# Scan kernel of an audio tower: three drives made on TensorE, a rewritten follower stage, and 124-row transfers in two pieces

## The chip, the cores and the metric

The kernel runs on one core of one Trainium2 chip. The metric is device time in microseconds for one execution of the whole program. The kernel before took 3965.47 us (median of three runs, 3963.53 to 3965.67). The profile shows one further execution of the same program.

## What is computed

The input is 64 sequences of 256 steps with 128 channels. Six stages follow one another, each on the layer norm of what stands so far, and all but the first add their result to it.

```
h = tokenizer(x)                    # conv over 9 steps, 128 -> 64, cosine scale and gate; 248 steps remain
h = h + mamba_block(norm(h))
h = h + mlp_with_4_experts(norm(h)) # top 2 of 4, and a shared one
h = h + attention(norm(h))          # 8 heads
h = h + moe(norm(h))                # top 2 of 8
```

The change is in the mamba block. Its recurrence runs over 248 steps t, for 256 channels and 16 states:

```
dt = softplus(...) ; u = silu(conv(...)) ; B, C = 16 rates each per step
h[t, d, s] = exp(dt[t, d] * A[d, s]) * h[t-1, d, s] + (dt[t, d] * u[t, d]) * B[t, s]
y[t, d]    = sum over s of C[t, s] * h[t, d, s]  + D[d] * u[t, d]
mamba_out  = (y * silu(z)) @ out_proj_w.T          # 256 -> 64
out1 = layernorm(x + mamba_out) ; f = relu(out1 @ w1 + b1) @ w2 + b2       # 64 -> 256 -> 64
result = layernorm(out1 + f)
```

All of it is float32.

## The kernel before

Each stage is a block of its own, with a hand-written list of instructions per engine. Semaphores order the engines among each other, and within an engine the order is that of the code. By the first and last transfers and instructions of the stages, the profiled execution spends 0 to 236 us in the tokenizer, 236 to 576 in the projections ahead of the recurrence ("min" in the names), 576 to 2196 in the recurrence ("scan"), 2196 to 2431 in the stage behind it ("mout": residual, layer norm, feed-forward, layer norm), and the remaining 1534 us in the experts, the attention and the last mixture, which the change touches only through a renamed helper.

Sequences are worked on in pairs, 32 of them; a pair has 2 x 248 = 496 columns. The 256 channels lie in two halves of 128 partitions. A sequence of 248 steps is also cut in two pieces of 124 (`HALF`) where steps lie on partitions, and this is why many transfers have 124 rows.

**Scan.** For each pair and each of 16 states a "drive" (dt times u, times the B row) is made, one for both halves (128 x 992). VectorE then runs two scan instructions of 128 x 496 (line 954), which take the decay from PSUM and the drive from SBUF. `POOL_DRIVES = (5, 10, 15)` names the states whose drives GpSimd makes (line 996); VectorE makes the other thirteen (line 937), each one state ahead of its use. GpSimd weighs every state with its C row (`weigh`, line 1006) into `part`, a ring of four tiles, and once per pair multiplies dt by u. TensorE adds each weighed state into `y_ps` with an identity matmul (`add_up`, line 840). At the head of a pair it waits for the gate of the pair before, starts `y_ps` anew with the D term (line 863) and projects the gated result with eight products of 64 columns (`project`, line 851). ScalarE makes the decays with an exponential (`feed`, line 893), one state after the other, just as VectorE frees the PSUM tile; it also copies dt*u to PSUM (`keep_dtu`, line 885) and the projected result to SBUF (`keep_out`). VectorE gates the pair before behind state 2 of the pair at hand, in two instructions (`gate`, line 961). SyncE asks for one rate tile (B and C rows of a state, broadcast to 128 partitions, a ring of eight) after each weighing, and behind five of them, once the gate is done, for the next pair's inputs (`load`, line 787, three planes of two halves) and for the store of the result.

**The stage behind.** Sixteen jobs of two pairs go through a software pipeline (`pipeline(eng, jobs, slots, steps)`: each step is given with its lag in jobs, and the steps are issued in the order of the list), with two buffers of each tile. A job loads three tiles of 124 rows (248 KB each) and stores four of 62 KB. The chain of a job goes: x1 = mix + xn, centring, squares on ScalarE, variance on VectorE, power on GpSimd, scaling on VectorE, four transposes on TensorE (line 1143), one eviction with gain and shift, eight products of 248 columns (line 1122) with weights padded by zeros for either sequence, four relus, sixteen pairs of 64-column products (line 1131), then VectorE adds the residual that GpSimd prepared in two passes, and the second norm follows.

**Tokenizer.** Its last step stores two tiles of 124 rows per job (line 257), and the next stage's first load is line 529.

## Time and profile before

| | us |
|---|---|
| median of three runs | 3965.47 |
| lowest and highest | 3963.53, 3965.67 |
| the profiled execution's own time | 3967.64 |
| its span, from first to last instruction | 3965.5 |
| TensorE busy in the span | 3148.5 (79%) |
| VectorE | 2933.7 (74%) |
| GpSimd | 2246.8 (57%) |
| ScalarE | 1679.5 (42%) |
| mean granted clock of TensorE | 0.90 of full |

The busy shares of the whole span say little, as the stages have different limits: the scan alone is 41% of the time. The costliest groups of instructions are GpSimd's weighings (1158.4 us), TensorE's add-ups (963.9 us) and VectorE's scans behind its own drives (929.7 us); all three run side by side in the same stage. In the names PE is TensorE, PEld its weight loads, DVE is VectorE, ACT is ScalarE, POOL is GpSimd, SP is SyncE, and a q behind an engine's name is its queue of issued transfers. PEclk is the clock granted to TensorE as a share of full speed.

### The profile page before, as it was taken

The page shows a single profiled execution, that of the slowest core. Times are in us where ns is not written, and L with a number is a line of the kernel's source. Part 1 is how long each engine was busy: PE and PEld are TensorE (multiplying, and loading weights), DVE is VectorE, ACT ScalarE, POOL GpSimd, SP SyncE. Part 2 cuts the span into 40 slices and gives each one's busy share as a digit, 9 for nine tenths or more (in the row PEclk, how much of TensorE's full clock was granted, in tenths as well). Part 3 has the DMA queues.
Part 4 walks back from the last instruction along what each step waited for, and adds up shares of the span by engine and source line. Part 5 has one row for each costly group of instructions (what it writes and reads, how often), then busy time and mean ns, then how long its engine had stood idle before and what let it go on. Part 6 is the DMA issues. An engine that isn't in the chain of part 4 may idle for free. (4 is left out here: it accounts for less than half of the span.)

```text
span 3965.5 us, 62288 instructions
## 1 busy us (share of the span) xinstructions
PE 3148.5 (79%) x17010; PEld 1801.2 (45%) x17010; DVE 2933.7 (74%) x4105; ACT 1679.5 (42%) x3130; POOL 2246.8 (57%) x1359
## 2 busy tenths in 40 slices
PE   8969966677777777777777585699898995799999
PEld 4545532233233233333233475466576775455555
DVE  2459969999999999999999577444454337455655
ACT  2247754444444444444444233344343333334443
POOL 2237769888888988998998575222211003122222
PEclk9979979999999998998998776799998995899999
DMA  2224455555555555555554222010100111333332
GB/s 84 70 100 173 179 198 188 194 197 197 195 195 191 199 196 190 200 197 188 201 196 163 62 82 63 23 26 24 30 26 19 35 35 49 83 73 74 74 73 56
DMA packets 203459, 475.61 MB, mean 120 GB/s; under 512 B 52232, under 2 KB 119160, under 8 KB 195192
## 3 DMA queue, kind: packets, MB, share of 16 engines
q1 hardware_dynamic: 203384, 474.69, 36.8%
q8 instruction: 38, 0.62, 0.1%
q14 instruction: 37, 0.30, 0.0%
HBM read 390.79 MB, written 79.74 MB: 119 GB/s over the span
## 5 line engine op out<-in xcount | busy, mean ns | idle before, releaser
L1006 POOL TENSOR_TENSOR scan.part<-scan.state,scan.bc 128x992 f32<-128x992 f32 x512 | 1158.4, 2287 | 167.4 <-DVE scan.state L954 91.9
L840 PE MATMUL scan.y_ps<-scan.part,keep.ident 128*128 128x496 f32 x2048 | 963.9, 607 | 273.2 <-POOL scan.part L1006 273.1
L893 ACT ACTIVATE scan.decay_ps<-scan.ins,scan.a_neg 128x494 f32<-128x494 f32 x1024 | 689.9, 676 | 870.0 <-DVE scan.state L954 870.0
L954 DVE TENSOR_TENSOR_SCAN scan.state<-scan.decay_ps,scan.drive 128x496 f32<-128x496 f32 x832 | 929.7, 1166 | 0.0
L840 PEld LDWEIGHTS scan.y_ps<-scan.part,keep.ident 128*128 128x128 f32 x2048 | 369.2, 194 | 845.8 <-POOL scan.part L1006 533.1
L937 DVE TENSOR_TENSOR scan.drive<-scan.dtu_ps,scan.bc 128x992 f32<-128x992 f32 x416 | 483.6, 1163 | 7.2 <-ACT scan.dtu_ps L885 7.2
L2449 POOL TENSOR_TENSOR moe2.accT<-moe2.accT,moe2.wy 128x256 f32<-128x256 f32 x217 | 157.2, 724 | 443.5 <-DVE moe2.wy L2416 443.5
L2405 DVE TENSOR_SCALAR moe2.hid<-moe2.hid_ps,moe2.b 128x256 f32<-128x256 f32 x496 | 217.2, 480 | 190.1 <-PE moe2.hid_ps L2322 190.1
L2373 ACT ACTIVATE moe2.hid<-moe2.hid_ps,moe2.b 128x256 f32<-128x256 f32 x496 | 207.8, 470 | 342.5 <-PE moe2.hid_ps L2322 342.5
L2322 PE MATMUL moe2.hid_ps<-moe2.now,moe2.w 64*128 64x256 f32 x1984 | 283.8, 405 | 6.6 <-ACT moe2.now L2386 6.6
L863 PE MATMUL scan.y_ps<-scan.ins,scan.d_diag 128*128 128x496 f32 x128 | 115.7, 1058 | 215.1 <-DVE scan.gated L961 190.8
L2333 PE MATMUL moe2.y_ps<-moe2.hid,moe2.w 128*64 128x256 f32 x1984 | 270.1, 393 | 8.7 <-DVE moe2.hid L2405 8.7
L2322 PEld LDWEIGHTS moe2.hid_ps<-moe2.now,moe2.w 64*128 64x128 f32 x1984 | 172.6, 187 | 105.3 <-issue 90.3
L996 POOL TENSOR_TENSOR scan.pdrive<-scan.dtu,scan.bc 128x992 f32<-128x992 f32 x96 | 219.7, 2288 | 0.0
L954 DVE TENSOR_TENSOR_SCAN scan.state<-scan.decay_ps,scan.pdrive 128x496 f32<-128x496 f32 x192 | 216.6, 1168 | 0.0
L2333 PEld LDWEIGHTS moe2.y_ps<-moe2.hid,moe2.w 128*64 128x64 f32 x1984 | 120.9, 136 | 127.9 <-issue 91.7
L1743 ACT ACTIVATE moe1.a_sb<-moe1.a_ps,moe1.b 128x256 f32<-128x256 f32 x248 | 104.0, 470 | 152.4 <-PE moe1.a_ps L1683 152.4
L863 PEld LDWEIGHTS scan.y_ps<-scan.ins,scan.d_diag 128*128 128x128 f32 x128 | 37.3, 321 | 272.7 <-issue 265.4
L2211 POOL TENSOR_TENSOR attend.oldb<-attend.old,attend.bo 128x256 f32<-128x256 f32 x31 | 22.5, 726 | 237.4 <-DMA attend.old<-h 237.4
L560 PE MATMUL min.xs_ps<-min.x,min.taps 64*128 64x248 f32 x1024 | 134.2, 418 | 24.7 <-DVE min.half_b L650 17.5
L304 PE MATMUL tok.feat_ps<-tok.xt,tok.w 128*64 128x496 f32 x576 | 141.0, 648 | 11.5 <-DMA tok.xt<-xT 11.5
L675 DVE SCALAR_TENSOR_TENSOR min.kept<-min.tu,min.conv 128x496 f32<-128x496 f32 x64 | 124.5, 1985 | 23.8 <-ACT min.tu L606 23.3
(276 smaller groups left out, 5028.2 us busy)
## 6 DMA issues: line engine op xcount, KB each, us to landing
scan.bc<-rates SPq DMA_DIRECT2D x512, 496.0 KB, 4.2
scan.ins<-spill SPq DMA_DIRECT2D x32, 1488.0 KB, 8.0
spill<-min.kept SPq DMA_DIRECT2D x32, 992.0 KB
moe2.gates<-spread SPq DMA_DIRECT2D x62, 512.0 KB, 6.2
spill<-min.steps SPq DMA_DIRECT2D x32, 496.0 KB, 2.7
tok.xt<-xT SPq DMA_DIRECT2D x16, 512.0 KB, 9.6
tokens<-tok.h SPq DMA_DIRECT2D x16, 248.0 KB
tokens<-tok.xn SPq DMA_DIRECT2D x16, 248.0 KB
```

Of the source, the lines that this page charges most:

```text
L840: last = pe.matmul(y_ps[k][:, 0:PAIR], ident[:, :], part[n % DEPTH][:, k, :], start=False, stop=(n == STATES - 1))
L863: pe.matmul(y_ps[k][:, 0:PAIR], d_diag[k][:, :], ins[s][:, U, k, :], start=True, stop=False)
L893: act.activation(decay[k][:, :, 1:L], dt[:, :, 1:L], ACT.Exp, scale=a_neg[:, k, n:n + 1]).then_inc(decay_ready, 1)
L937: dve.tensor_tensor(drive[n % DEPTH][:, :, :], dtu_ps[:, :, 0:PAIR], over_tiles(bc[n % RING][:, 0, :], KH), ALU.mult).then_inc(driven, 1)
L954: dve.tensor_tensor_scan(state[n % DEPTH][:, k, :], decay_ps[k][:, 0:PAIR], source[:, k, :], 0.0, ALU.mult, ALU.add).then_inc(scanned, 1)
L996: pool.tensor_tensor(pdrive[at % 2][:, :, :], dtu[s][:, :, :], over_tiles(bc[n % RING][:, 0, :], KH), ALU.mult).then_inc(pool_driven, 1)
L1006: pool.tensor_tensor(part[n % DEPTH][:, :, :], state[n % DEPTH][:, :, :], over_tiles(bc[n % RING][:, 1, :], KH), ALU.mult).then_inc(parted, 1)
L2322: last = pe.matmul(hid_ps[e % 2][a][:, k * COLS:(k + 1) * COLS], w1[rows[a], at:at + P], now[s][rows[a], :], start=True, stop=True, skip_g ...
L2333: last = pe.matmul(y_ps[e % 2][a * D:(a + 1) * D, 0:COLS], w2[:, e, k, :], hid[e % 2][k][:, a, :], start=(k == 0), stop=(k == KE - 1))
L2373: last = act.activation(hid[e % 2][k][:, 0, :], hid_ps[e % 2][0][:, k * COLS:(k + 1) * COLS], ACT.Relu, bias=b1[:, e, k:k + 1])
L2405: last = dve.tensor_scalar(hid[e % 2][k][:, 1, :], hid_ps[e % 2][1][:, k * COLS:(k + 1) * COLS], b1[:, e, k:k + 1], 0.0, ALU.add, ALU.max)
L2449: pool.tensor_tensor(accT[s][:, :], accT[s][:, :], wy[(s + e) % 2][:, :], ALU.add).then_inc(added, 1)
```

## The change

In the scan, `PE_DRIVES = (8, 11, 14)` names three states whose drives TensorE now makes, and GpSimd's three become states 5, 7 and 15, so that VectorE makes ten. For a drive on TensorE, dt*u of a pair is transposed at the end of the pair before (`turn`, eight transposes, `shared_ps`) and kept in SBUF by ScalarE (`keep_turned`, `dtuT`). The B row of the state is loaded as a column (`load_columns`, six transfers of 448 or 48 single elements per pair), and ScalarE scales the identity with it (`lay`, four activations per state, `diag`). A drive is then eight products of 124 columns (`make_drive` of TensorE), which leave it in `shared_ps`, from where the scan instruction reads it. The decays of these three states go to a tile in SBUF, `decay_sb`, so that they can be made ahead. For these states only the C row of the rate tile is loaded. The projection writes to the same PSUM tile as drives and transposes, `shared_ps`, and stands ahead of the D term now. The gate becomes one instruction of 128 x 992.

In the stage behind, buffers of the inputs are four deep, the lags run from 0 to 7, and GpSimd makes x1. The first layer has four products of 496 columns, with the weights of the two sequences in the two halves of the rows. The residual goes into the second layer's accumulation as a product of the shifted, transposed tile `o1bT` with the identity. The norms' inverse root is a square root on ScalarE and a reciprocal on VectorE where it was a power on GpSimd.

Every transfer of 124 rows in the tokenizer's store, the scan's store and the stage behind is made as two, of 112 and of 12 rows (`move_rows`). The helper `dve_variance` is split in two, of which the old users call both halves.

```diff
+    def act_root(self, act, s, k):
+        n = self.rows
+        act.wait_ge(self.var_ready, k)
+        act.activation(self.veps[s][0:n, :], self.var[s][0:n, :], ACT.Sqrt, bias=self.minus_half[0:n, 0:1],
+                       scale=self.gain / D).then_inc(self.veps_ready, 1)
...
+    def dve_rstd(self, dve, s, k):
+        n = self.rows
+        dve.wait_ge(self.veps_ready, k)
+        dve.reciprocal(self.rstd[s][0:n, :], self.veps[s][0:n, :]).then_inc(self.rstd_ready, 1)
...
+EVEN_ROWS = HALF // 16 * 16
+PIECES = (slice(0, EVEN_ROWS), slice(EVEN_ROWS, HALF))
+MOVED = 16 * len(PIECES)
+def move_rows(eng, out, source, done, **how):
+    for rows in PIECES:
+        eng.dma_start(out[rows], source[rows], **how).then_inc(done, 16)
...
-    POOL_DRIVES = (5, 10, 15)
+    POOL_DRIVES = (5, 7, 15)
+    PE_DRIVES = (8, 11, 14)
+    BLOCKS = PAIR // HALF
...
+    LAID_BEHIND = {0: 0, 1: 1, 9: 2}
+    BEHIND = {1: 8, 6: 11, 9: 14}
...
+                def load_columns(t, s):
+                    for j, n in enumerate(PE_DRIVES):
+                        move_rows(sp, bT[s][:, j, :],
+                                  rates[bass.ds(number(t, s), 1), n, 0, :].rearrange("a (q t) -> t (a q)", t=HALF),
+                                  bT_in[s], allow_slow_non_contiguous=True)
...
+                    if n in PE_DRIVES:
+                        sp.dma_start(bc[n % RING][:, 1, :],
+                                     rates[bass.ds(number(t, s), 1), n, 1, :].broadcast_to([P, PAIR])
+                                     ).then_inc(bc_in[n % RING], 16)
+                        return
...
+                            load_columns(*job_after(t, s))
...
-                    pe.wait_ge(out_kept, number(t, s))
+                    if not is_job(t, s, PAIRS - 1):
+                        pe.wait_ge(turned_kept, (number(t, s) + 2) * KH)
...
+                def turn(t, s, k):
+                    pe.wait_ge(dtu_ready, number(t, s) + 1)
+                    if not is_job(t, s, 0):
+                        pe.wait_ge(scanned, ((number(t, s) - 1) * STATES + PE_DRIVES[-1]) * KH + KH + k + 1)
+                    for q in range(BLOCKS):
+                        last = pe.transpose(shared_ps[0:HALF, k, q * P:(q + 1) * P],
+                                            dtu[s][:, k, q * HALF:(q + 1) * HALF], ident[:, :])
+                    last.then_inc(turned, 1)
+                def make_drive(t, s, n):
+                    j = PE_DRIVES.index(n)
+                    pe.wait_ge(laid, (number(t, s) * NPE + j + 1) * BLOCKS)
+                    if j == 0:
+                        pe.wait_ge(turned_kept, (number(t, s) + 1) * KH)
+                        pe.wait_ge(out_kept, number(t, s))
+                    else:
+                        pe.wait_ge(scanned, (number(t, s) * STATES + PE_DRIVES[j - 1] + 1) * KH + KH)
+                    pe.sem_inc(seen, 1)
+                    for k in halves:
+                        for q in range(BLOCKS):
+                            last = pe.matmul(shared_ps[:, k, q * HALF:(q + 1) * HALF], dtuT[0:HALF, k, q, :],
+                                             diag[j][0:HALF, q, :], start=True, stop=True)
+                        last.then_inc(pe_driven, 1)
...
+                        project(*job_before(t, s))
...
+                        if n in BEHIND:
+                            make_drive(t, s, BEHIND[n])
+                    if not is_job(t, s, PAIRS - 1):
+                        for k in halves:
+                            turn(*job_after(t, s), k)
...
                 def feed(t, s, n):
 
-                    count = number(t, s) * STATES + n
+                    if n in PE_DRIVES:
+                        j = PE_DRIVES.index(n)
+                        before = number(t, s) * STATES + PE_DRIVES[j - 1] - (STATES if j == 0 else 0)
+                        if j == 0 and is_job(t, s, 0):
+                            before = -1
+                    else:
+                        before = number(t, s) * STATES + n - (2 if n - 1 in PE_DRIVES else 1)
                     for k in halves:
                         dt = ins[s][:, DT, k, :].rearrange("p (b t) -> p b t", b=2)
-                        act.wait_ge(scanned, count * KH + k - KH + 1 + KH)
-                        act.activation(decay[k][:, :, 1:L], dt[:, :, 1:L], ACT.Exp,
+                        act.wait_ge(scanned, (before + 1) * KH + k + 1)
+                        act.activation((kept_decay if n in PE_DRIVES else decay)[k][:, :, 1:L], dt[:, :, 1:L], ACT.Exp,
+                def keep_turned(t, s, k):
+                    act.wait_ge(turned, number(t, s) * KH + k + 1)
+                    act.activation(dtuT[0:HALF, k, :, :], shared_ps[0:HALF, k, :].rearrange("t (q c) -> t q c", q=BLOCKS),
+                                   ACT.Copy).then_inc(turned_kept, 1)
+                def lay(t, s, j):
+                    act.wait_ge(bT_in[s], (t + 1) * MOVED * NPE)
+                    if not is_job(t, s, 0):
+                        act.wait_ge(pe_driven, ((number(t, s) - 1) * NPE + j + 1) * KH)
+                    for q in range(BLOCKS):
+                        act.activation(diag[j][0:HALF, q, :], ident[0:HALF, 0:HALF], ACT.Copy,
+                                       scale=bT[s][0:HALF, j, q:q + 1]).then_inc(laid, 1)
...
+                        if n in LAID_BEHIND:
+                            lay(t, s, LAID_BEHIND[n])
+                        if n == EARLY and not is_job(t, s, 0):
+                            for k in halves:
+                                keep_turned(t, s, k)
+                        if n == EARLY + 2 and not is_job(t, s, 0):
...
+                    dve.tensor_tensor(gated[:, :, :], ins[s][:, SZ, :, :], y_ps[:, :, 0:PAIR],
+                                      ALU.mult).then_inc(gated_ready, 1)
...
+        AT_ONCE, DEEP = 2, 4
...
+                run(sp, [(0, load_x), (2, load_h1), (7, store)])
...
+                def first_layer(t, s):
+                    pe.wait_ge(o1T_ready, job(t, s) + 1)
+                    wait_job(pe, hid_ready, t, s, 1, per=UNITS)
+                    pe.sem_inc(seen, 1)
+                    for k in halves:
+                        for b in seqs:
+                            feats = slice(b * D, (b + 1) * D)
+                            pe.matmul(hid_ps[b][k][:, 0:COLS_JOB], w1[feats, k * P:(k + 1) * P], o1T[s % 2][feats, :],
+                                      start=True, stop=True, skip_group_check=True).then_inc(hid_done, 1)
+                def second_layer(t, s):
+                    pe.wait_ge(o1bT_ready, job(t, s) + 1)
+                    pe.wait_ge(hid_ready, (job(t, s) + 1) * UNITS)
+                    wait_job(pe, norm2.centred, t, s, 2)
+                    pe.sem_inc(seen, 1)
+                    for q in range(TILES // 2):
+                        pe.matmul(f_ps[s % 2][0:HALF, q * P:(q + 1) * P], o1bT[s][:, q * HALF:(q + 1) * HALF],
+                                  ident[:, :], start=True, stop=False, skip_group_check=True)
+                        for b in seqs:
                             for k in halves:
+                                last = pe.matmul(f_ps[s % 2][0:HALF, (2 * q + b) * D:(2 * q + b + 1) * D],
+                                                 hid[s % 2][b][k][:, q * HALF:(q + 1) * HALF], w2[:, k, :], start=False,
+                                                 stop=(k == KH - 1), skip_group_check=True)
...
+                run(pe, [(3, second_layer), (0, turn), (1, first_layer)])
...
+                    act.activation(o1bT[s][:, :], turn_ps[:, 0:COLS_JOB], ACT.Identity, bias=both_col[:, :],
+                                   scale=gain_col[:, :]).then_inc(o1bT_ready, 1)
...
+                run(act, [(1, keep_turned), (0, square(norm1)), (2, relu(0)), (4, square(norm2)), (0, root(norm1)),
+                          (2, relu(1)), (4, root(norm2)), (2, relu(2)), (2, relu(3))])
...
+                run(dve, [(0, centre1), (4, centre2), (0, variance(norm1)), (4, variance(norm2)), (0, scale1),
+                          (4, scale2)])
...
+                def add_input(t, s):
+                    pool.wait_ge(x_in[s], (t + 1) * 2 * MOVED)
+                    wait_job(pool, norm1.centred, t, s, 2)
+                    pool.tensor_tensor(x1[s % 2][0:HALF], mix[s][0:HALF], xn[s][0:HALF], ALU.add).then_inc(x1_ready, 1)
...
+                run(pool, [(0, add_input), (5, finish), (4, shift_h1)])
```

The first place at which instructions move is TensorE's row at the head of a pair in the scan's loop. `y_ps` is the accumulator of a pair, `part` a weighed state. Before:

```order
L863 MATMUL scan.y_ps<-scan.ins,scan.d_diag 128x496 x2
L851 MATMUL scan.out_ps<-scan.half_out,scan.gated 124x64 x8
L838 ISA
L840 MATMUL scan.y_ps<-scan.part,keep.ident 128x496 x2
L838 REGISTER_ALU
L840 MATMUL scan.y_ps<-scan.part,keep.ident 128x496 x2
L838 REGISTER_ALU
L840 MATMUL scan.y_ps<-scan.part,keep.ident 128x496 x2
```

And after:

```order
L920 MATMUL scan.shared_ps<-keep.ident,scan.dtu 124x128 x4
L918 REGISTER_ALU
L920 MATMUL scan.shared_ps<-keep.ident,scan.dtu 124x128 x4
L902 ISA
L909 MATMUL scan.shared_ps<-scan.half_out,scan.gated 124x64 x8
L946 ISA
L949 MATMUL scan.y_ps<-scan.ins,scan.d_diag 128x496 x2
L892 ISA
L894 MATMUL scan.y_ps<-scan.part,keep.ident 128x496 x2
L892 REGISTER_ALU
L894 MATMUL scan.y_ps<-scan.part,keep.ident 128x496 x2
L927 ISA
L929 REGISTER_ALU
L937 MATMUL scan.shared_ps<-scan.diag,scan.dtuT 128x124 x8
```

The projection (now into `shared_ps`) has moved ahead of the D term, eight transposes of the next pair's dt*u stand behind the last add-up, and behind the second add-up stands the drive of state 8, eight products of 124 columns.

The second place is ScalarE's row at the scan's start, from the exponential of A on. Before:

```order
L885 ACTIVATE scan.dtu_ps<-scan.dtu 128x496 x2
L893 ACTIVATE scan.decay_ps<-scan.ins,scan.a_neg 128x2x247 x30
L885 ACTIVATE scan.dtu_ps<-scan.dtu 128x496 x2
L893 ACTIVATE scan.decay_ps<-scan.ins,scan.a_neg 128x2x247 x2
```

And after:

```order
L976 ACTIVATE scan.dtu_ps<-scan.dtu 128x496 x2
L997 ACTIVATE scan.dtuT<-scan.shared_ps 124x512 x2
L991 ACTIVATE scan.decay_ps<-scan.ins,scan.a_neg 128x2x247 x2
L1006 ACTIVATE scan.diag<-keep.ident,scan.bT 124x124 x4
L991 ACTIVATE scan.decay_ps<-scan.ins,scan.a_neg 128x2x247 x2
L1006 ACTIVATE scan.diag<-keep.ident,scan.bT 124x124 x4
L991 ACTIVATE scan.decay_ps<-scan.ins,scan.a_neg 128x2x247 x12
L991 ACTIVATE scan.decay_sb<-scan.ins,scan.a_neg 128x2x247 x2
L991 ACTIVATE scan.decay_ps<-scan.ins,scan.a_neg 128x2x247 x2
L1006 ACTIVATE scan.diag<-keep.ident,scan.bT 124x124 x4
L991 ACTIVATE scan.decay_ps<-scan.ins,scan.a_neg 128x2x247 x2
L991 ACTIVATE scan.decay_sb<-scan.ins,scan.a_neg 128x2x247 x2
```

Two evictions of the transposed dt*u, and twelve activations that lay diagonals, stand between the decays, the first four of them ahead of the second state's decays; the decays of states 8 and 11 go to `decay_sb`.

The third place is TensorE's row for one job of the stage behind. `hid_ps` is the hidden layer, `f_ps` its output. Before:

```order
L1143 MATMUL mout.turn_ps<-keep.ident,mout.y 128x124 x4
L1122 MATMUL mout.hid_ps<-mout.o1T,mout.w_0 128x248
L1122 MATMUL mout.hid_ps<-mout.o1T,mout.w_1 128x248
L1122 MATMUL mout.hid_ps<-mout.o1T,mout.w_0 128x248
L1122 MATMUL mout.hid_ps<-mout.o1T,mout.w_1 128x248
L1122 MATMUL mout.hid_ps<-mout.o1T,mout.w_0 128x248
L1122 MATMUL mout.hid_ps<-mout.o1T,mout.w_1 128x248
L1122 MATMUL mout.hid_ps<-mout.o1T,mout.w_0 128x248
L1122 MATMUL mout.hid_ps<-mout.o1T,mout.w_1 128x248
L1131 MATMUL mout.f_ps<-mout.w,mout.hid 124x64 x16
```

And after, in the steady part:

```order
L1275 MATMUL mout.turn_ps<-keep.ident,mout.y 128x124 x4
L1250 MATMUL mout.hid_ps<-mout.o1T,mout.w 128x496 x4
L1260 MATMUL mout.f_ps<-keep.ident,mout.o1bT 124x128
L1264 MATMUL mout.f_ps<-mout.w,mout.hid 124x64 x4
L1260 MATMUL mout.f_ps<-keep.ident,mout.o1bT 124x128
L1264 MATMUL mout.f_ps<-mout.w,mout.hid 124x64 x4
L1260 MATMUL mout.f_ps<-keep.ident,mout.o1bT 124x128
L1264 MATMUL mout.f_ps<-mout.w,mout.hid 124x64 x4
L1260 MATMUL mout.f_ps<-keep.ident,mout.o1bT 124x128
L1264 MATMUL mout.f_ps<-mout.w,mout.hid 124x64 x4
```

Eight products of 248 columns became four of 496, and four products of the residual with the identity, 128 columns each, stand between the 64-column products.

## Rows read from the trace of the kernel before

The groups stand in the order in which the prediction comes to them.

**Rows 1.** Busy time of stretches: from:to, us, engines, PEclk, DMA share, GB/s.

```profile
576.00:2196.00 1620.00, 1147.05 (x2688) 487.97 (x2688) 1602.03 (x1508) 730.32 (x1121) 1439.82 (x640) 0.92 0.56 193
2196.00:2435.00 239.00, 156.22 (x832) 138.63 (x832) 154.01 (x212) 69.55 (x112) 143.43 (x96) 0.74 0.24 71
```

**Rows 2.** Timeline of VectorE in the scan: start us, us, engine, line, op, operands.

```profile
1012.12 1.16 DVE L937 TENSOR_TENSOR scan.drive<-scan.dtu_ps,scan.bc 128x992 f32<-128x992 f32 x1
1013.21 4.42 DVE L954 TENSOR_TENSOR_SCAN scan.state<-scan.decay_ps,scan.drive 128x496 f32<-128x496 f32 x4
...
1017.55 1.16 DVE L937 TENSOR_TENSOR scan.drive<-scan.dtu_ps,scan.bc 128x992 f32<-128x992 f32 x1
...
1045.79 1.22 DVE L961 TENSOR_TENSOR scan.gated<-scan.ins,scan.y_ps 128x496 f32<-128x496 f32 x2
...
2146.57 0.64 DVE L961 TENSOR_TENSOR scan.gated<-scan.ins,scan.y_ps 128x496 f32<-128x496 f32 x1
```

**Rows 3.** Timeline of TensorE and GpSimd, head of a pair and middle; idle in brackets.

```profile
1000.37 1.84 PE L851 MATMUL scan.out_ps<-scan.half_out,scan.gated 128*124 128x64 f32 x16
...
1047.15 2.02 PE L863 MATMUL scan.y_ps<-scan.ins,scan.d_diag 128*128 128x496 f32 x2 [6.71 <-DVE scan.gated L961]
...
1004.08 4.54 POOL L1006 TENSOR_TENSOR scan.part<-scan.state,scan.bc 128x992 f32<-128x992 f32 x2 [1.46 <-PE scan.y_ps L840]
...
1020.03 4.52 POOL L1006 TENSOR_TENSOR scan.part<-scan.state,scan.bc 128x992 f32<-128x992 f32 x2
1024.51 2.29 POOL L996 TENSOR_TENSOR scan.pdrive<-scan.dtu,scan.bc 128x992 f32<-128x992 f32 x1
```

**Rows 4.** Groups of instructions by line, 1000 to 1404 us: count, busy us, mean ns.

```profile
L840 PE MATMUL scan.y_ps<-scan.part,keep.ident 128*128 128x496 f32 x512 | 238.2, 601 | 67.7 <-POOL scan.part L1006 67.7
...
L893 ACT ACTIVATE scan.decay_ps<-scan.ins,scan.a_neg 128x494 f32<-128x494 f32 x259 | 174.5, 676 | 219.0 <-DVE scan.state L954 219.0
```

**Rows 5.** Timeline of SyncE's DMA queue, then a stretch with 128-row transfers.

```profile
2228.47 2.77 SPq L1070 DMA_DIRECT2D mout.mix<-mixed  x1
...
574.00:592.00 18.00, 3.64 (x4) 1.17 (x4) 7.06 (x12) 5.15 (x8) 3.93 (x2) 0.50 0.85 315
```

**Rows 6.** A transfer of single elements (min/median/max ns of issue); groups of ScalarE.

```profile
L2275 SPq DMA_DIRECT2D moe2.b<-m_b x2: 587/1283/1979, 3381.7 to 3386.8; - x2
...
L638 ACT ACT_TABLE_LOAD x16 | 20.5, 1283 | 0.3
```

**Rows 7.** Timeline of TensorE in the stage behind; VectorE's passes there.

```profile
2274.22 6.88 PE L1131 MATMUL mout.f_ps<-mout.w,mout.hid 128*124 128x64 f32 x32 [3.45 <-ACT mout.hid L1159]
...
2288.37 3.58 PE L1131 MATMUL mout.f_ps<-mout.w,mout.hid 128*124 128x64 f32 x32
2293.32 3.61 PE L1122 MATMUL mout.hid_ps<-mout.o1T,mout.w 128*128 128x248 f32 x16 [0.94 <-ACT mout.o1T L1167]
...
L86 DVE TENSOR_REDUCE mout.norm_var<-mout.norm_sq 124x8 f32<-124x512 f32 x32 | 21.8, 680 | 6.6 <-ACT mout.norm_sq L81 6.6
```

**Rows 8.** First pair: the second input load, landing times of all, second state's scans.

```profile
580.68 0.44 SPq L787 DMA_DIRECT2D scan.ins<-spill  x1
...
DMA to landing us min/median/max: 6.2/8.0/16.8
...
591.20 2.26 DVE L954 TENSOR_TENSOR_SCAN scan.state<-scan.decay_ps,scan.drive 128x496 f32<-128x496 f32 x2
```

**Rows 9.** Tokenizer's last store, next load; the follower's first product and its end.

```profile
225.71 0.50 SPq L257 DMA_DIRECT2D tokens<-tok.xn  x1
...
235.73 0.59 SPq L529 DMA_DIRECT2D min.w_in<-in_w  x1
...
2224.03 1.06 PE L1143 MATMUL mout.turn_ps<-keep.ident,mout.y 124*128 124x124 f32 x4 [29.37 <-DVE mout.y L100]
...
2423.44 1.26 POOL L1254 TENSOR_TENSOR mout.h<-mout.y2g,mout.h1b 124x512 f32<-124x512 f32 x1 [1.35 <-DVE mout.y2g L1217]
...
2431.18 0.07 DVE L1355 MEMSET pre1.w<- 128x8 f32 x1 [7.82 <-PEq L38]
```

337 lines of the change are left out of this document (161 added, 176 removed).

## The prediction

> **What bounds the kernel now.** I read the busy time by stretch first. The scan stage takes 1620 us and VectorE (DVE) is busy for 1602 of them; in the stage behind it, 239 us long, no engine is busy for more than 156 us and the DMA share is 0.24 [rows 1]. So the scan has one bound, and its follower has another kind.
>
> Scan: the timeline of VectorE shows the rhythm. A drive starts at 1012.12 and the next scan at 1013.21, so a drive costs 1.09 us; four scans reach to 1017.55, 1.085 each. A state with a drive costs 1.09 + 2 x 1.085 = 3.26 us, one without 2.17. The gate starts at 1045.79 in one pair and at 2146.57 twenty-two pairs later: 50.04 us a pair [rows 2]. 13 x 3.26 + 3 x 2.17 = 48.9, and 1.15 for the gate makes the 50.04; VectorE never rests. Next comes GpSimd (POOL), whose instructions start 2.24 us apart (1020.03, two weighings, 1024.51): 16 weighings, 3 drives, 1 product, 20 x 2.24 = 44.9 us of 50.04 [rows 3]. TensorE (PE) needs at least 1.66 us for an add-up, four records of 0.415, though the mean record of a stretch, with its pipeline, shows 0.60 [rows 4].
>
> The follower: a transfer of 124 rows (248 KB) holds the DMA queue for 2.77 us when others stand behind it, 90 GB/s; while the scan is filled, 128-row transfers run at 315 GB/s with a share of 0.85 [rows 5]. The stage moves three loads and 248 KB of stores per job, four times 2.77 = 11.1 us of some 12.4 us a job (the 239 us less fill and drain, over 16), with two buffers only. Here transfers, and the chain of engines that hands buffers back, set the pace.
>
> **The change, part by part.** The sum is made against the profiled execution's own 3967.6 us; the median of the runs, 3965.5, lies 2 us lower.
>
> *Scan, steady pair.* Three drives leave VectorE (8, 11 and 14, to TensorE), and the two halves of the gate become one instruction (about 1.1). Its floor is 10 x 3.26 + 6 x 2.17 + 1.1 = 46.7 us. GpSimd keeps 20 instructions, 44.9 us. TensorE gains three drives of eight products of 124 columns, 16 records each. No row has just this shape; project's 64-column records stand 0.107 us apart (16 in 1.84) and are set by weight loads, and a 124-column record needs a quarter of 0.415, so 0.10: I take 0.12, 1.9 us a drive, with 0.20 (loads and columns one after the other) as the upper end [rows 3]. With eight transposes (0.9) a pair is 26.6 + 1.7 + 1.7 + 5.7 + 0.9 = 36.6 us at full clock, below 46.7. ScalarE gains twelve small activations and two evictions, some 4 us, beside 32 decays of 0.68 [rows 4]: 28 of 47 us, and the decays for the three states go to a tile of their own, made ahead. SyncE gains six issues for columns and one for the store; two column transfers of 1024 single elements issued in 0.59 and 1.98 us [rows 6]; these, of 448 and 48, I take at 0.5, 3 us of SyncE (12 at the dear end), and little of the queue. The rate transfer asked for behind them has about 15 us before VectorE wants it.
>
> What is late next is the head of a pair. Now TensorE sits idle 6.71 us before the gate's result, runs its first products at the lower of its two clocks, 1.2 instead of 2.4 GHz (2.02 us for two records), and GpSimd waits 1.46 us for the first add-up, because part tiles are four deep [rows 3]. After the change project comes first, and it waits for two evictions of some 0.6 us (a decay is 0.68) that ScalarE makes behind state 3's decays: the chain is 1.0 us later. Between the second and third add-up stands a drive of 1.9 us. GpSimd's slack shrinks from 5.1 us to 46.7 - 44.9 = 1.8, and it must wait about 2 us (part 4 for add-up 0) and 0.9 us (part 6 for add-up 2). 44.9 + 2.9 = 47.8 us; GpSimd and TensorE together become the bound, 1.1 us above VectorE's floor. With full clock at the head the wait is under 1 us and a pair takes 47.0. The gap ahead of TensorE's first product will be 4 to 5 us. A gap of 3.45 us is followed by work at the lower clock (32 records in 6.88 us against 3.58 at the higher) [rows 7], so I take 47.8. Ends: 47.0 and 48.6.
>
> *Scan, first pair.* ScalarE lays diagonals behind the first decays, and needs the columns, issued behind both input loads. The second load is issued at 580.68 and the longest landing is 16.8 us: 597.5. Then 0.6 for the columns, 1.2 for the four activations, 0.7 for a decay: the second state's scan starts at about 599.5 rather than 591.20 [rows 8]. +8 us once (0 to 10).
>
> Sum of the scan: 32 x (50.04 - 47.8) = 72, less 8: -64 us (ends -89 and -38).
>
> *The stage behind.* TensorE per job: hidden 3.3 (3.61 less drain), output 3.4, transposes 0.45, and the residual as four products with the identity, 0.9: 8.0 us at full clock [rows 7]. VectorE: nine 124x512 passes of 0.7 and two reciprocals, 6.8 [rows 7]; GpSimd three passes of 1.26 [rows 9] where it had four and two powers; ScalarE what it has now, 70 us over 16 jobs [rows 1], and one eviction and two roots, 5.6. Transfers: 992 KB a job at 315 GB/s, 3.2 us, with four buffers. TensorE is the bound: 16 x 8.0 = 128 us. Ahead of its first transpose lie 28.0 us now (2224.03 - 2196) [rows 9]; two queued loads give back 4, the first Sqrt costs a table load of 1.28 us [rows 6]: 25.5. The output step lags by three jobs, which leaves TensorE some 8 us emptier in the fill. Behind the last product stand seven passes and GpSimd's last one, 6.5 us, and then 6.5 more to the next stage, as now (2424.7 to 2431.2). 25.5 + 136 + 13 = 175; I add 3 for collisions and take 178 against 235 (2196 to 2431.18) [rows 9]: -57 us. Ends: -66, and -15 if the clock stays at the 0.74 of now [rows 1] (128/0.74 = 173, 45 more).
>
> The Trainium skill (DMA: Bandwidth & Descriptors, Rules for kernel authors) says that two transfers to disjoint partition halves aren't worth making, since both go over the same engines; by that, the split earns nothing and costs an issue each. The same page (Why a DMA increments its semaphore by 16 and not by 1) says that the number of engines is the largest up to 16 that divides the outer dimension of both sides, hence 4 for 124 rows and 16 for 112. The trace agrees with the second: 90 GB/s is 0.29 of 315 [rows 5].
>
> *Tokenizer.* It is TensorE's; only its end changes. The last store is issued at 225.71 and the next stage's first load at 235.73 [rows 9]. Two transfers of 2.77 become some 0.9 each: -4 us (ends -6 and 0).
>
> *Elsewhere.* The Sqrt table pushes out the exponential's, so one load of 1.28 us comes back in a later stage [rows 6]: +1.
>
> Sum: -64 - 57 - 4 + 1 = -124. 3967.6 - 124 = 3843.6, and 2 less as a median: about 3841 us.
>
> **Rivals.**
> A. The drive on TensorE is dearer: 0.20 us a record, 3.2 us a drive. Then 3.9 us more on TensorE's chain from gate to state 11, and VectorE waits for drive 11: a pair takes 50.0, the scan gains nothing and pays 8. For it: weight loads change with every product. Against: 248-column records run at 0.21 us beside theirs. 3965.5 + 8 - 60 = 3913.
> B. The follower keeps its clock of 0.74: -15 in place of -57: 3883. For it: half its products have 64 columns. Against: the gaps of 1 to 3.5 us ahead of its bursts go.
> C. The split moves no faster; then the follower stays at 11 us of transfers a job and its gain is the deeper buffers' alone, about 5; the tokenizer gains nothing: 3965.5 - 64 - 5 + 1 = 3897. Against it stand rows 5.
> D. The single-element columns hold the queue: with 5 us a pair, the rate tiles for drives 13 and 15 land late and a pair takes 51.2: 3965.5 + 37 + 8 - 60 = 3950. Against: the cheaper of the two 1024-element issues; for it, the dearer.
> E. Slower. The many small products let TensorE's clock sink in the scan. It needs 36.6 us of full clock; at a mean of 0.92 [rows 1] that is 40, but at 0.70 it is 52.3 a pair, and 32 x 2.3 + 8 = 82 us are lost, more than the 60 gained elsewhere: about 3987. It decides below 0.71. Against: TensorE's longest pauses shrink from 6.7 to 4 or 5 us.
> F. More than forecast: full clock at the head, 47.0 a pair: 3816.
>
> **How the numbers follow.** What this kernel's measurement can tell from no change is about 0.2%, 8 us. Forecast 0.62 (own range 3820 to 3868), A 0.11, B 0.07, C 0.04, D 0.04, E 0.05, F 0.07. The range runs from F's edge, 3803, to 3905, past B and C; A, D and E are left out, with no more than 0.2. Faster: all but E and most of D's tail, 0.93; same 0.02; slower 0.05.
>
> **What would show it.** In the new trace: VectorE's gate every 47 to 48 us, with short waits ahead of state 11; GpSimd busy for 95% of the scan, its waits on TensorE's add-ups; TensorE's drives 1.9 us; one idle stretch of 8 us on VectorE near 592; the follower at 8 us a job, TensorE busy throughout, a granted clock near 0.9. Wrong would be a pair of 50 us or more, a rate tile that somebody waits for, or a follower with a DMA share still at its old plateau.

## The result

The changed kernel takes 3798.16 us (median of four, 3795.44 to 3798.78), the kernel before in the same runs 3965.57 us: a ratio of 0.9576 with a 95% interval of 0.9559 to 0.9593. The forecast was 3841 us with a range of 3803 to 3905; the time lies 5 us under the range. The profiled execution has a span of 3796.2 us against 3965.5.

The first and last events of the stages divide these 169 us. Below, for the kernel after, stand the timeline rows of the tokenizer's last store and the next stage's first load (before: [rows 9]), the scan's first load, its last gate, the follower's first product and the next stage's first instruction.

```profile
221.93 0.46 SPq L200 DMA_DIRECT2D tokens<-tok.xn  x1
225.98 0.59 SPq L554 DMA_DIRECT2D min.w_in<-in_w  x1
...
565.23 0.40 SPq L818 DMA_DIRECT2D scan.a_log<-a_log  x1
...
2102.87 1.19 DVE L1085 TENSOR_TENSOR scan.gated<-scan.ins,scan.y_ps 128x992 f32<-128x992 f32 x1 [6.45 <-PE scan.y_ps L894]
...
2127.95 1.06 PE L1275 MATMUL mout.turn_ps<-keep.ident,mout.y 124*128 124x124 f32 x4 [21.83 <-DVE mout.y L115]
...
2257.90 0.07 DVE L1483 MEMSET pre1.w<- 128x8 f32 x1 [6.94 <-PEq L38]
```

| stage | before | after | change | forecast |
|---|---|---|---|---|
| up to the scan's first load | 574.45 | 565.23 | -9.2 | -4 |
| scan, first load to last gate | 1616.96 | 1537.64 | -79.3 | -64 |
| follower, last gate to the next stage's memset | 239.77 | 155.03 | -84.7 | -57 |
| all behind | 1534.3 | 1538.3 | +4.0 | +1 |

(The scan before: first load at 574.45, last gate at 2191.41.) In the first part of the profile's page TensorE now reads 3267.6 us (86%), VectorE 2783.3 (73%), ScalarE 1820.8 (48%), GpSimd 2170.1 (57%).

The busy times of three stretches after (columns as in [rows 1]): the scan in its middle, the follower once it runs, and the follower as a whole.

```profile
1000.00:1400.00 400.00, 341.92 (x1177) 185.53 (x1175) 396.98 (x365) 225.13 (x417) 383.03 (x171) 0.94 0.58 192
2150.00:2200.00 50.00, 49.99 (x387) 40.59 (x387) 47.97 (x80) 38.77 (x73) 29.28 (x21) 1.00 0.49 130
2104.00:2258.00 154.00, 114.68 (x848) 91.10 (x848) 106.68 (x180) 88.47 (x162) 65.21 (x48) 0.86 0.42 109
```

In 400 us of scan VectorE is busy for 397 and GpSimd for 383; TensorE has gone up to 342 at a clock of 0.94. The follower's TensorE is busy without a gap at a clock of 1.00; as a whole the stage has 0.86, where it had 0.74 [rows 1].

### The profile page after: what moved, and what is told of

Its sections match the earlier page's. It is cut to its first block and busy times, and to the rows that moved or that the text cites. A ratio compares the mean times of both kernels' runs of the same rounds, so it can differ in the third digit from the quotient of the medians.

```text
span 3796.2 us, 67619 instructions
## 1 busy us (share of the span) xinstructions
PE 3267.6 (86%) x18802; PEld 1979.8 (52%) x18802; DVE 2783.3 (73%) x3946; ACT 1820.8 (48%) x3628; POOL 2170.1 (57%) x1311
## 5 line engine op out<-in xcount | busy, mean ns | idle before, releaser
L1130 POOL TENSOR_TENSOR scan.part<-scan.state,scan.bc 128x992 f32<-128x992 f32 x512 | 1159.1, 2295 | 87.2 <-PE scan.y_ps L894 70.5
L894 PE MATMUL scan.y_ps<-scan.part,keep.ident 128*128 128x496 f32 x2048 | 927.8, 593 | 97.3 <-POOL scan.part L1130 97.3
L991 ACT ACTIVATE scan.decay_ps<-scan.ins,scan.a_neg 128x494 f32<-128x494 f32 x832 | 553.4, 672 | 656.6 <-DVE scan.state L1079 656.5
L1079 DVE TENSOR_TENSOR_SCAN scan.state<-scan.decay_ps,scan.drive 128x496 f32<-128x496 f32 x640 | 713.3, 1168 | 9.8 <-ACT scan.decay_ps L991 9.8
L1058 DVE TENSOR_TENSOR scan.drive<-scan.dtu_ps,scan.bc 128x992 f32<-128x992 f32 x320 | 373.4, 1167 | 7.2 <-ACT scan.dtu_ps L976 7.2
L1079 DVE TENSOR_TENSOR_SCAN scan.state<-scan.decay_sb,scan.shared_ps 128x496 f32<-128x496 f32 x192 | 216.9, 1171 | 12.7 <-ACT scan.decay_sb L991 7.0
L937 PEld LDWEIGHTS scan.shared_ps<-scan.diag,scan.dtuT 124*128 124x128 f32 x1536 | 187.5, 193 | 45.2 <-issue 45.2
L909 PE MATMUL scan.shared_ps<-scan.half_out,scan.gated 128*124 128x64 f32 x512 | 99.0, 377 | 124.1 <-ACT scan.dtuT L997 122.7
L937 PE MATMUL scan.shared_ps<-scan.diag,scan.dtuT 124*128 124x124 f32 x1536 | 187.8, 275 | 0.7 <-issue 0.7
L909 PEld LDWEIGHTS scan.shared_ps<-scan.half_out,scan.gated 128*124 128x124 f32 x512 | 94.0, 285 | 131.4 <-issue 131.4
```

Of the source, the lines that this page charges most:

```text
L894: last = pe.matmul(y_ps[:, k, 0:PAIR], ident[:, :], part[n % DEPTH][:, k, :], start=False, stop=(n == STATES - 1))
L909: last = pe.matmul(shared_ps[0:HALF, 0, (2 * half + b) * D:(2 * half + b + 1) * D], gated[:, k, at:at + HALF], half_out[:, k, :], start=(k ...
L937: last = pe.matmul(shared_ps[:, k, q * HALF:(q + 1) * HALF], dtuT[0:HALF, k, q, :], diag[j][0:HALF, q, :], start=True, stop=True)
L991: act.activation((kept_decay if n in PE_DRIVES else decay)[k][:, :, 1:L], dt[:, :, 1:L], ACT.Exp, scale=a_neg[:, k, n:n + 1]).then_inc(dec ...
L1058: dve.tensor_tensor(drive[n % DEPTH][:, :, :], dtu_ps[:, :, 0:PAIR], over_tiles(bc[n % RING][:, 0, :], KH), ALU.mult).then_inc(driven, 1)
L1079: dve.tensor_tensor_scan(state[n % DEPTH][:, k, :], factor[:, 0:PAIR], source[:, k, 0:PAIR], 0.0, ALU.mult, ALU.add).then_inc(scanned, 1)
```

## The scan after

Four gates of VectorE, two early in the scan and two later (timeline; start, duration, engine, line):

```profile
1021.92 1.16 DVE L1085 TENSOR_TENSOR scan.gated<-scan.ins,scan.y_ps 128x992 f32<-128x992 f32 x1
...
1068.90 1.16 DVE L1085 TENSOR_TENSOR scan.gated<-scan.ins,scan.y_ps 128x992 f32<-128x992 f32 x1
...
1163.00 1.16 DVE L1085 TENSOR_TENSOR scan.gated<-scan.ins,scan.y_ps 128x992 f32<-128x992 f32 x1
...
1210.39 1.16 DVE L1085 TENSOR_TENSOR scan.gated<-scan.ins,scan.y_ps 128x992 f32<-128x992 f32 x1
```

They stand 46.98 and 47.39 us apart. Over 30 pairs the distance is 47.23 us in the mean (643.40 to 2060.29), where it was 50.04 [rows 2]: two pairs at 46.98 and one at 47.1, then three at 47.4, over and over. The head of one of the quick pairs on TensorE; then, from one of the slower pairs, the head, GpSimd's two waits and VectorE's wait for the drive of state 11:

```profile
1019.17 1.04 PE L920 MATMUL scan.shared_ps<-keep.ident,scan.dtu 128*124 128x128 f32 x8
1023.86 2.41 PE L909 MATMUL scan.shared_ps<-scan.half_out,scan.gated 128*124 128x64 f32 x16 [3.66 <-ACT scan.dtuT L997]
1026.06 3.11 PE L949 MATMUL scan.y_ps<-scan.ins,scan.d_diag 128*128 128x496 f32 x4
...
1032.33 1.95 PE L937 MATMUL scan.shared_ps<-scan.diag,scan.dtuT 124*128 124x124 f32 x16
...
1164.93 3.43 PE L909 MATMUL scan.shared_ps<-scan.half_out,scan.gated 128*124 128x64 f32 x16 [3.63 <-ACT scan.dtuT L997]
1168.16 3.62 PE L949 MATMUL scan.y_ps<-scan.ins,scan.d_diag 128*128 128x496 f32 x4
...
1173.71 4.57 POOL L1130 TENSOR_TENSOR scan.part<-scan.state,scan.bc 128x992 f32<-128x992 f32 x2 [1.81 <-PE scan.y_ps L894]
1178.82 6.78 POOL L1130 TENSOR_TENSOR scan.part<-scan.state,scan.bc 128x992 f32<-128x992 f32 x3 [0.55 <-PE scan.y_ps L894]
...
1187.26 2.26 DVE L1079 TENSOR_TENSOR_SCAN scan.state<-scan.decay_sb,scan.shared_ps 128x496 f32<-128x496 f32 x2 [0.31 <-PE scan.shared_ps L937]
```

In the quick pair the transposes end at 1020.2, a pause of 3.66 us follows, and then the projection takes 2.41 us (1.84 at full clock [rows 3]) and the D term 3.11 us for its four records; the first drive comes at 1032.33 and takes 1.95 us. One pair doesn't stand for all: over the scan the projection takes from 2.38 to 3.54 us and the D term from 2.93 to 3.62, so the head lies in part or wholly at the lower clock. In the slower pair it is nearly all at the lower clock (3.43 and 3.62 us; the granted clock over both is 0.51, against 0.67 in the quick pair) behind the same pause, and VectorE waits 0.31 us for the drive of state 11, which it doesn't in the pairs of 46.98 us. GpSimd waits 1.81 us for add-up 0 and 0.55 us for add-up 2. The forecast had 2 and 0.9 us for these two waits, a drive at 1.9 us, and a pause of 4 to 5 us ahead of a head at the lower clock.

The first pair: SyncE's column transfers, ScalarE's first diagonals, and VectorE's one long wait.

```profile
572.23 18.16 SPq L200 DMA_DIRECT2D scan.bT<-rates  x12
...
590.04 1.26 ACT L1006 ACTIVATE scan.diag<-keep.ident,scan.bT 124x124 f32<-124x124 f32 x4 [10.83 <-DMA scan.bT<-rates]
...
591.97 2.27 DVE L1079 TENSOR_TENSOR_SCAN scan.state<-scan.decay_ps,scan.drive 128x496 f32<-128x496 f32 x2 [9.84 <-ACT scan.decay_ps L991]
```

Twelve column transfers keep SyncE for 18.16 us, and the second state's scan waits 9.84 us for ScalarE, which waits 10.83 us for the columns (forecast: 8).

## The follower after

TensorE's rows of a job (timeline; the pair ahead of the shape, as 64*128, is the height and width of the weights):

```profile
2165.77 0.59 PE L1275 MATMUL mout.turn_ps<-keep.ident,mout.y 124*128 124x124 f32 x4
2166.29 1.93 PE L1250 MATMUL mout.hid_ps<-mout.o1T,mout.w 64*128 64x496 f32 x8
2168.16 0.48 PE L1260 MATMUL mout.f_ps<-keep.ident,mout.o1bT 128*124 128x128 f32 x2
2172.55 0.59 PE L1275 MATMUL mout.turn_ps<-keep.ident,mout.y 124*128 124x124 f32 x4
```

A job takes 6.78 us, not the 8.0 of the forecast. Transposes (0.52 from start to start), identity and 64-column products (4.4) are as forecast; the first layer takes 1.87 us where 3.3 were assumed.

## Experiments on the follower

The kernel before stood at 3966.10 us beside the first four of these, at 3963.28 beside the fifth and at 3964.86 beside the last, so differences of 2 or 3 us from the changed kernel's 3798.16 are not read.

**Whole transfers.** The changed kernel without the split: `-PIECES = (slice(0, EVEN_ROWS), slice(EVEN_ROWS, HALF))`, `+PIECES = (slice(0, HALF),)`.

> The changed kernel with every 124-row transfer in one piece again. Theory 1 (a 124-row transfer holds the queue for 2.77 us, 90 GB/s, and a 112-row one runs at full width): the stage behind the scan moves three 248 KB loads and 248 KB of stores per job, so a job goes from 6.8 to about 11 us and the stage from 156 to about 220 us; the tokenizer's end loses about 9 us; the scan, which stores 124 KB per pair, stays. About 3798 + 64 + 9 = 3870 us. Rival (two pieces are no faster than one): 3798 us, within 4.

Measured: 3876.42 us, ratio to before 0.9776 (0.9760 to 0.9793), 78 us over the changed kernel. The follower takes 210.0 us instead of 155.0, the scan 1555.8 instead of 1537.6, and the tokenizer's last issue to the next load 9.93 us instead of 4.05. Its rows: SyncE's columns of one pair, VectorE's drives with their waits, and the follower's stretch.

```profile
1235.41 6.94 SPq L200 DMA_DIRECT2D scan.bT<-rates  x3
...
L1058 DVE TENSOR_TENSOR scan.drive<-scan.dtu_ps,scan.bc 128x992 f32<-128x992 f32 x308 | 359.3, 1167 | 17.6 <-DMA scan.bc<-rates 17.5
...
2128.00:2336.00 208.00, 133.54 (x845) 99.10 (x844) 122.37 (x178) 88.94 (x162) 66.81 (x48) 0.78 0.27 81
```

Theory 1 holds: the follower loses 55 us where 64 were expected. That the total came within 7 us of the forecast is partly luck, as the tokenizer lost less than was said and the scan did not stay, which was not expected: in one piece, three column transfers of 496 single elements keep SyncE for 6.94 us in this pair (up to 7.9 in others), where six of 448 and 48 take 4.38 in a pair of the changed kernel (3.8 to 5.3), and VectorE waits 17.5 us in all for rate tiles, which it never does in the changed kernel. That looks like rival D's mechanism, small. The store of the scan's result went back to one piece in the same edit, and no run tells the two apart.

**The split alone.** The kernel before, with `move_rows` in the tokenizer's store, the scan's store and the follower's transfers, and nothing else of the change.

> The kernel before, with only the 124-row transfers of the tokenizer's store, the scan's store and the stage behind made in two pieces. Theory 1 (transfers set the pace of the old stage behind, 11.1 of 12.4 us a job): the stage gains 25 to 45 us, until TensorE at its lower clock (9.8 us busy a job) stops it; with 9 us of the tokenizer about 3965 - 9 - 35 = 3921 us. Rival (the chain of engines over two buffers set the pace, the transfers lay hidden): only the tokenizer's 9 us, 3956 us.

Measured: 3950.69 us, ratio 0.9960 (0.9946 to 0.9974): 15 us less. The follower goes from 239.8 to 231.9 us only. The stretch, and the group of the 64-column products with the waits ahead of them:

```profile
2196.00:2416.00 220.00, 155.99 (x832) 136.85 (x832) 156.40 (x209) 69.85 (x112) 144.63 (x96) 0.76 0.28 75
...
L1137 PE MATMUL mout.f_ps<-mout.w,mout.hid 128*124 128x64 f32 x512 | 68.4, 296 | 16.3 <-ACT mout.hid L1165 16.3
```

The clock stays at 0.76, and TensorE waits 16.3 us for ScalarE's relus (19.0 before). The rival is right: with the transfers split, the chain of engines over two buffers still holds the old stage within 8 us of where it was. Of the 85 us that the follower gained, the split alone gives 8, the rewrite alone 30 (240 to 210), and both together 85. Each takes away one of two limits that lay close together.

**The first layer on full height.** Weights padded with zeros to 128 rows, in one tile per sequence:

```diff
-  pe.matmul(hid_ps[b][k][:, 0:COLS_JOB], w1[feats, k * P:(k + 1) * P], o1T[s % 2][feats, :], ...)
+  pe.matmul(hid_ps[b][k][:, 0:COLS_JOB], w1[b][:, k * P:(k + 1) * P], o1T[s % 2][:, :], ...)
```

> The changed kernel with the first layer's weights of each sequence padded with zeros to 128 rows, four products of 128 rows by 496 columns in place of four of 64 rows. Theory 1 (the two row halves of TensorE work at the same time, which is why eight 496-column records take 1.86 us): the first layer takes 8 x 0.415 = 3.3 us, a job 8.2 us instead of 6.8, the stage about 23 us longer, 3821 us. Rival (a 496-column record is cheaper per column than two of 248): no change, 3798 us.

Measured: 3814.82 us, ratio 0.9619 (0.9603 to 0.9635); the follower takes 173.7 us, 18.7 more. The same eight records:

```profile
2171.91 3.50 PE L1251 MATMUL mout.hid_ps<-mout.o1T,mout.w 128*128 128x496 f32 x8
2175.24 0.38 PE L1261 MATMUL mout.f_ps<-keep.ident,mout.o1bT 128*124 128x128 f32 x2
```

3.33 us from its start to the next product (2175.24), against 1.87; the job is 8.05 us long, which is the forecast's 8.0. The error in the length of a job lies in the row halves.

**Order of the halves.** `for b in seqs` outside `for k in halves`, and the relus to match, so that TensorE gets half 0, half 0, half 1, half 1.

> The changed kernel with the first layer's four 64-row products ordered half 0, half 0, half 1, half 1 instead of alternating. Theory 1 (neighbouring products in different row halves run side by side): only the second and the third overlap, so the layer takes 3 x 0.83 = 2.5 us instead of 1.9, about 10 us over the stage. Rival (nothing runs side by side): 1.9 us as now, no change.

Measured: 3795.31 us in one execution, the layer unchanged:

```profile
2173.61 1.94 PE L1250 MATMUL mout.hid_ps<-mout.o1T,mout.w 64*128 64x496 f32 x8
...
2174.13 0.59 PE L1250 MATMUL mout.hid_ps<-mout.o1T,mout.w 64*128 64x496 f32 x2
```

So the order of issue within these four doesn't matter. The second row is the timeline of a shorter window inside the first: two of the eight records together span 0.59 us, what one record alone spans, so they start at once. The other starts come in twos as well (2173.61, 2174.55, 2174.96), as they do in the changed kernel. That left two readings: halves side by side whatever the order, or a half-height product being quick by itself.

**All in one half.** `w1[0:D, ...]` and `o1T[s % 2][0:D, :]` for both sequences; the second sequence's hidden layer is then that of the first.

> The changed kernel with all four products of the first layer read from rows 0 to 63 (so the second sequence of a job gets the first one's hidden layer). Theory 1 (products in the two different row halves of TensorE run side by side, the order of issue apart): all in one half, the layer takes 3.3 us instead of 1.86 and the stage is about 17 us longer, 3815 us. Rival (a product of 64 rows takes half the time of one of 128 rows, wherever it lies, which the order's having no effect speaks for): 1.9 us, 3796 us as now.

Measured: 3942.45 us in one execution, 144 us more than the changed kernel, which neither theory had. TensorE's first layer, and two stretches of the stage:

```profile
2142.75 6.98 PE L1250 MATMUL mout.hid_ps<-mout.o1T,mout.w 64*128 64x496 f32 x8
2149.66 0.57 PE L1260 MATMUL mout.f_ps<-keep.ident,mout.o1bT 128*124 128x128 f32 x1
...
2150.00:2200.00 50.00, 50.00 (x164) 35.83 (x163) 20.72 (x33) 17.02 (x31) 10.33 (x8) 0.50 0.15 41
2200.00:2300.00 100.00, 100.00 (x326) 71.66 (x326) 41.45 (x66) 32.79 (x60) 27.13 (x20) 0.50 0.23 63
```

At a granted clock of 0.50 (1.2 of 2.4 GHz) the eight records take 6.91 us from start to the next product, 0.86 each, by estimate 0.43 at full clock, as much as full-height records (3.33 / 8 = 0.42). A half-height product is not quicker by itself: the two halves worked side by side. The rest is the clock. In the changed kernel it is 1.00 from 2150 on; here TensorE is busy for 50 of 50 and 100 of 100 us and stays at 0.50.

**The other half.** The same with rows 64 to 127, in several executions; the first sequence's hidden layer is that of the second.

> As the run in which the first layer's four products all read rows 0 to 63, now all from rows 64 to 127 (the first sequence of a job gets the second one's hidden layer). That run showed TensorE busy without a pause and yet granted 0.50 of its clock through the whole stage, in a single execution. Theory 1 (products in one row half alone leave the clock at its lower level here, whichever half): clock 0.50 in the stage again, the layer 7.0 us, about 3940 us. Rival (that execution was a chance one): clock near 1.0 once the stage is under way, the layer 3.5 us, 3815 us.

Measured: 3941.99 us (3941.44 to 3942.27, three runs), ratio 0.9943 (0.9920 to 0.9966).

```profile
2200.00:2300.00 100.00, 100.00 (x325) 71.66 (x326) 41.44 (x66) 32.79 (x60) 26.60 (x20) 0.50 0.24 64
```

The same 0.50. It belongs to the kernel, not to an execution, and to neither half in particular. Why the clock doesn't rise there is open; no run here varies what might decide it.

## Experiments on the scan

All times of pairs are the mean distance of the gates over 30 pairs. The kernel before stood at 3964.01 us beside the first four of these, and at 3963.28 beside the last three.

**Eight tiles for weighed states.** `part` is a ring of eight, GpSimd waits for `summed` eight back.

> The changed kernel with eight tiles for the weighed states instead of four. Theory 1 (GpSimd is what sets 47.4 us a pair from about the twelfth pair on: 45.0 us of work and 2.4 us of waits for the add-ups of states 0 and 2): the waits go, GpSimd needs 45.0 us, and every pair runs at VectorE's floor of 46.98 us; 20 pairs x 0.42 = 8 us less, 3790 us. Rival (VectorE's own short waits ahead of states 8 and 14 set it): no change.

Measured: 3811.61 us, ratio 0.9614 (0.9601 to 0.9627). GpSimd's waits for TensorE are gone, as expected, and yet a pair takes 47.74 us instead of 47.23, and the kernel is 13 us slower. TensorE's head and VectorE's wait ahead of state 11:

```profile
1218.40 3.54 PE L910 MATMUL scan.shared_ps<-scan.half_out,scan.gated 128*124 128x64 f32 x16 [6.42 <-ACT scan.dtuT L998]
1221.73 3.62 PE L950 MATMUL scan.y_ps<-scan.ins,scan.d_diag 128*128 128x496 f32 x4
...
1241.10 2.26 DVE L1080 TENSOR_TENSOR_SCAN scan.state<-scan.decay_sb,scan.shared_ps 128x496 f32<-128x496 f32 x2 [0.70 <-PE scan.shared_ps L938]
```

Both theories fall. With GpSimd no longer held back, the last add-up of a pair comes earlier, but the head waits for the gate and the kept tile as before: the pause grows to 6.42 us, from 3.4 to 4.9 (the first pair apart). The head doesn't start later for it (1.95 us behind the gate, which stands at 1216.45; 1.94 in the changed kernel), but it is at the lower clock in every pair now: the projection takes 3.54 us each time, where it took between 2.38 and 3.54, and the D term 3.62. TensorE then works without a gap and is late with the drive of state 11 by 0.70 us a pair. The granted clock of the two kernels over the same 1000 us, the changed one first:

```profile
1000.00:2000.00 1000.00, 861.54 (x2971) 471.38 (x2970) 992.01 (x912) 562.77 (x1037) 954.17 (x425) 0.94 0.59 191
...
1000.00:2000.00 1000.00, 849.96 (x2933) 483.44 (x2932) 980.49 (x901) 557.54 (x1026) 943.29 (x419) 0.89 0.57 188
```

**The D term first.** TensorE's row: D term, add-up 0, projection, add-up 1.

> The changed kernel with the D term and the first add-up ahead of the projection in TensorE's row. Theory 1 (GpSimd's 1.8 us wait for add-up 0 comes from the head of the pair, which starts only when ScalarE has kept the transposed tile): add-up 0 is done about 3 us earlier, the 1.8 us wait goes, the one at the third add-up grows by at most 1 us, a pair runs at 46.98 us, 3790 to 3794 us. Rival (the wait moves in full to the next add-ups, since the same work stands ahead of them): 47.4 us a pair as now, 3798 us.

Measured: 3811.88 us, ratio 0.9617 (0.9604 to 0.9630), a pair 47.75 us. ScalarE's copy of the result, and VectorE's scan of state 5:

```profile
1224.51 0.38 ACT L1014 ACTIVATE scan.out_sb<-scan.shared_ps 124x256 f32<-124x256 f32 x1 [2.31 <-PE scan.shared_ps L909]
...
1225.49 2.27 DVE L1080 TENSOR_TENSOR_SCAN scan.state<-scan.decay_ps,scan.drive 128x496 f32<-128x496 f32 x2 [0.75 <-ACT scan.decay_ps L992]
```

ScalarE's copy stands in its row ahead of the next decays and now waits 2.31 us for the projection, so VectorE waits 0.75 us for a decay. GpSimd still waits (82.2 us over the scan, 70.5 in the changed kernel), as the rival said. Neither theory had VectorE's wait: a step was moved later, and what stood behind its reader was held.

**Columns early in the first pair.** `load_columns(0, 0)` behind the fourth rate tile.

> The changed kernel with the columns of the first pair asked for behind the fourth rate tile, ahead of the second input load. Theory 1 (VectorE's one wait of 9.84 us near 592 is ScalarE's wait for the columns): the wait shrinks to 0 to 4 us, 3789 to 3792 us. Rival (twelve column transfers cost 18 us of SyncE wherever they stand, and now delay rate tiles 4 to 7): the wait moves to state 4 and nothing is gained, 3798 us.

Measured: 3786.07 us, ratio 0.9550 (0.9537 to 0.9563), 12 us less. Column transfers and VectorE's wait:

```profile
572.98 6.91 SPq L200 DMA_DIRECT2D scan.bT<-rates  x6
582.71 7.51 SPq L200 DMA_DIRECT2D scan.bT<-rates  x6
...
586.12 2.27 DVE L1080 TENSOR_TENSOR_SCAN scan.state<-scan.decay_ps,scan.drive 128x496 f32<-128x496 f32 x2 [0.52 <-ACT scan.decay_ps L992]
```

The wait falls from 9.84 to 0.52 us, and the twelve transfers take 14.4 us of SyncE instead of 18.2. Theory 1 holds; the scan is 8.9 us shorter (1528.7). The other 3 us of the 12 are not the edit's: everything behind the follower is 3.2 us shorter here than in the trace of the changed kernel, and it is shorter in all other runs too.

**Four drives.** `PE_DRIVES = (8, 10, 12, 14)`, `BEHIND = {1: 8, 6: 10, 8: 12, 10: 14}`, `LAID_BEHIND = {0: 0, 1: 1, 8: 2, 9: 3}`, eight tiles.

> The changed kernel with a fourth drive on TensorE (states 8, 10, 12 and 14, behind add-ups 1, 6, 8 and 10), taken from VectorE, and eight tiles for the weighed states. Theory 1 (VectorE's floor is 9 x 3.26 + 7 x 2.17 + 1.1 = 45.6 us, GpSimd's 45.0): 45.7 to 46.2 us a pair, about 35 us less than the changed kernel, 3760 us. Rival (one tile for drives and two states between them is too tight, VectorE waits about 1 us ahead of each of states 10, 12 and 14): 47.5 us or more a pair, no gain.

Measured: 3866.02 us, ratio 0.9750 (0.9736 to 0.9763), a pair 49.51 us.

```profile
1238.90 3.54 PE L910 MATMUL scan.shared_ps<-scan.half_out,scan.gated 128*124 128x64 f32 x16 [6.41 <-ACT scan.dtuT L998]
...
1211.51 2.27 DVE L1080 TENSOR_TENSOR_SCAN scan.state<-scan.decay_sb,scan.shared_ps 128x496 f32<-128x496 f32 x2 [3.92 <-PE scan.shared_ps L938]
```

The pause is 6.41 us again, and the drive of state 10 is 3.92 us late here and 2.79 in the next pair. The rival is right on the time. The experiment with eight tiles gave the reason to test: the head, not the number of drives.

**The gate one state earlier.** `-EARLY = 3`, `+EARLY = 2`: gate behind state 1, kept tile and result one state earlier.

> The changed kernel with VectorE's gate, ScalarE's keeping of the transposed tile and of the result, and SyncE's input load one state earlier (gate behind state 1). Theory 1 (the head of the pair is late because gate and kept tile are): TensorE's pause shrinks from 3.7 to about 1.5 us, its head starts 3 us earlier at a better clock, GpSimd's waits go, VectorE waits 0.3 to 0.7 us for the last add-up at the gate: 47.0 to 47.4 us a pair, 3785 to 3798 us. Rival (the gate, now ahead of the last add-up, stalls VectorE by 1.5 us or more each pair): over 3820 us.

Measured: 3786.41 us, ratio 0.9554 (0.9538 to 0.9569).

```profile
1205.61 2.65 PE L909 MATMUL scan.shared_ps<-scan.half_out,scan.gated 128*124 128x64 f32 x16 [2.78 <-ACT scan.dtuT L997]
```

Every pair takes 46.98 us, VectorE's floor. The pause is 2.78 us (it had been forecast at 1.5), the projection takes from 1.92 to 3.54 us, GpSimd waits only for VectorE once the scan is under way (60.4 us), and the feared stall at the gate doesn't come.

**The same with eight tiles.**

> The same earlier gate with eight tiles for the weighed states. In the run with eight tiles alone TensorE paused 6.42 us ahead of the head and VectorE then waited 0.7 us a pair for the drive of state 11. Theory 1 (the pause costs clock, and the late head makes that drive late): with the head 3 us earlier the pause is about 3 us, the drive is in time, and a pair runs at VectorE's 46.98 us: scan 10 to 14 us shorter than with eight tiles alone, 3786 to 3792 us after its 3811. Rival (something else in the eight tiles costs time, such as their place in memory): 3805 us or more.

Measured: 3787.98 us, ratio 0.9559 (0.9543 to 0.9574), every pair 46.98 us.

```profile
1207.61 3.54 PE L910 MATMUL scan.shared_ps<-scan.half_out,scan.gated 128*124 128x64 f32 x16 [2.78 <-ACT scan.dtuT L998]
```

The eight tiles cost nothing once the head is early: 24 us less than with eight tiles alone. In this pair the projection still takes 3.54 us at the lower clock (in others down to 1.92), and yet no pair is longer: here it was the head's earlier start, one state ahead of where it stood, that brought the drive in time, and not its clock. Something else in the eight tiles, the rival, is ruled out.

**Four drives on an early head.** `EARLY = 2`, eight tiles, `PE_DRIVES = (8, 10, 12, 14)`, `BEHIND = {1: 8, 5: 10, 7: 12, 9: 14}`, `LAID_BEHIND = {0: 0, 1: 1, 5: 2, 7: 3}`, and the first pair's columns early.

> Four drives on TensorE (behind add-ups 1, 5, 7 and 9), eight tiles, the earlier gate, and the first pair's columns early. Theory 1 (VectorE waited 3.9 us a pair for the drive of state 10 only because TensorE's head was late and slow): that wait falls under 1 us, a pair takes 45.6 to 46.8 us, 3740 to 3775 us. Rival (four drives are too many between two heads for one PSUM tile: TensorE waits for the scan before it, VectorE for the drive): 47.5 us or more a pair, 3795 us or more.

Measured: 3751.67 us (3747.15 to 3754.19), ratio 0.9462 (0.9447 to 0.9478). It beats both kernels, the changed one by 46 us.

```profile
1230.98 1.92 PE L911 MATMUL scan.shared_ps<-scan.half_out,scan.gated 128*124 128x64 f32 x16 [1.58 <-ACT scan.dtuT L999]
1232.73 1.88 PE L951 MATMUL scan.y_ps<-scan.ins,scan.d_diag 128*128 128x496 f32 x4
...
1000.00:2000.00 1000.00, 899.68 (x3394) 502.16 (x3395) 992.49 (x913) 621.53 (x1152) 977.21 (x435) 0.96 0.59 190
```

In this pair the pause is 1.58 us, and behind it the projection takes 1.92 us and the D term's four records 1.88: full clock. In most pairs the projection takes 1.92; in every fourth or so the pause is about 2.6 us and the projection about 3.5. A pair takes 46.09 us in the mean, 45.8 in most. The drives also stand behind other add-ups than in the first run with four, so that the early head alone would do is not shown. VectorE and GpSimd are both within 3% of always busy, so little is left to move between the engines.

## Why the prediction was wrong

It said -124 us, and the range's lower end was -162; the medians differ by -167. All four parts had the right sign, and the range was missed by a little on the sum of two terms: the follower gained 28 us more than forecast and the scan 15.

- **VectorE's floor and the scan's events.** Right: ten drives, one gate instruction, 46.98 us a pair at best (forecast 46.7 as floor; VectorE also waits 0.22 us a pair for a decay of `decay_sb`), a drive of 1.95 us (1.9), no rate tile late, TensorE's head partly or wholly at the lower clock behind a pause, GpSimd's two waits. Rivals A, D and E did not come; F's period came near, but not by F's reason, since the head is not at full clock.
- **The size of the scan's term.** Missed: 47.8 us a pair was the sum of GpSimd's work and its waits in every pair. The mis-sized term is the wait: the forecast had 2.9 us a pair, and the run 70.5 us over 30 pairs, 2.35 a pair. With 44.9 of work that makes 47.25, and the mean is 47.23. The 0.57 us over 30 pairs are 17 us, about the miss (-79.3 against -64). But the forecast also made GpSimd's waits the cause, and that the runs don't bear out: with eight tiles they were gone, and a pair took 47.74. What lengthens VectorE's row beyond 46.98 is its own wait for the drive of state 11, some 0.3 us in the slower pairs, 5.3 us over the scan, and 0.70 in every pair with eight tiles. So the near agreement of GpSimd's sum with the mean doesn't show that GpSimd sets the pace. The forecast also read one head for all: in the kernel before, too, the projection takes from 1.84 to 3.42 us from pair to pair.
- **The first pair.** Right within 2 us: 9.84 us of wait for 8, and the first gate 7.1 us later after its first load than before (78.17 against 71.06).
- **TensorE's job in the follower.** This is the step that failed most. The forecast carried the first layer over at its old time, 3.3 us, since the columns stay the same. It overlooked that the weights had moved from padded full height into the two row halves. The layer takes 1.87 us; 16 jobs of it are 23 us, and the padded run gave 18.7 of them back. A job is 6.78 us for 8.0, 19.5 us over 16 jobs; with 5 us of the fill (below) and the 3 us that were added for collisions and didn't come, that is the follower's 28. The Trainium skill says it (TensorE: Matmul & The Clock Gate, Why this matters for your kernels): products that use different groups of rows run at once, while one of small height alone is no quicker. The trace agrees with both halves of this, with 1.87 us in two halves and 3.33 in full height, and 0.86 us a record at half the clock in one half alone. The Trainium skill (TensorE: Matmul & The Clock Gate, Part 3: Packing small matmuls) also says that products start and end strictly in the order of issue. By that, the order 0, 0, 1, 1 leaves only the second and third products side by side, an estimate of 3 x 0.83 = 2.5 us; the run took 1.94 us as before, with its records starting in twos. Here the measurement decides.
- **The follower's fill.** -7.5 us to the first product (32.6 to 25.1 from the last gate) where -2.5 was forecast.
- **Two limits in the follower.** The working named both transfers and chain. The split alone gave 8 us and the rewrite alone 30; rival C's condition, a split that moves no faster, did not come (78 us without it), and its price for the rewrite without the split, a gain of about 5 us, was too low by 25.
- **Clock (rival B).** Right to reject: 1.00 in the steady part.
- **Tokenizer.** The split gives 5.9 us at its end (9.93 to 4.05 us from last issue to the next load), forecast 4. The other 3 us of the 9.2 are not the split's: with whole transfers this point stood at 230.80, before at 235.73, and among the other runs it scatters from 225.3 to 229.9.
- **Behind.** +4 for +1. One more load of a table (1.28 us, ahead of the exponential of `top1.score`) is there. The rest stays open: the stretch takes 1538.3 us in this trace, more than in any other run (1533.0 to 1537.0, and 1534.3 before).

## What to carry to other kernels

Before a term is carried over because "the columns are the same", look at the shape that the profile gives behind the operands: 64*128 in two halves took 1.87 us for what 128*128 did in 3.33. In a kernel whose engines are all near the bound, slack given to one of them can turn into a longer pause on another. Here that pause delayed nothing by itself, but the work behind it was at the lower clock in every pair: taking a wait away made the kernel 13 us slower, and starting the head of a pair earlier made the same edit free. Read such a head in all pairs before comparing, since within one run the same eight products took between 2.38 and 3.54 us. Where two limits lie close together, test each alone before crediting either: 8 and 30 us alone, 85 together.

## What was not expected of the hardware

- TensorE busy for 100 of 100 us at a granted clock of 0.50, in two kernels whose first layer used one row half only (3942 us), where the same products spread over both halves had 1.00 (3798 us).
- Four products over two row halves took 1.93 and 1.94 us in the two orders of issue, their records starting two at a time.
- Behind pauses of 3.4 to 4.9 us the projection took from 2.38 to 3.54 us, behind 6.1 to 6.4 us always 3.54, and behind 2.8 us still from 1.92 to 3.54.
- Single-element transfers: six of 448 and 48 elements kept SyncE for 3.8 to 5.3 us a pair, three of 496 for 6.9 to 7.9 us, and twelve at the scan's start for 18.16 us behind the second input load or 14.4 us with half of them ahead of it.
